# A new prelude, half of batch zero's stack on GpSimd's queue, and the output bias by a product with ones

## The chip, the cores and the metric

The kernel runs on 1 core of a Trainium2 chip. The metric is the device time of one execution in microseconds (us). PE is TensorE, DVE is VectorE, ACT is ScalarE, POOL is GpSimd, and SP is SyncE, which here only issues DMAs.

## The reference

A block of a transformer over x of 8 batches x 256 tokens x 128 columns, all fp32. Linear attention with 16 heads of 8 columns and 128 random features, then a mixture of 8 experts of which each token uses 2:

```
xn  = layernorm(x); q, k, v = split(xn @ W_qkv.T)
q_p, k_p = elu(q_h @ proj_h) + 1, elu(k_h @ proj_h) + 1        # per head h: 8 -> 128 features
attn = (q_p @ (k_p.T @ v)) / (q_p @ sum(k_p) + 1e-8)
x   = x + attn @ W_out.T + b_out
h   = gelu(layernorm(x) @ w1[e] + b1[e]) @ w2[e] + b2[e]         # top 2 experts e of the token
x   = x + sum over its experts of softmax weight * h
```

## The kernel before

Each engine has its own program; they are tied by semaphores alone, and the order on each engine is written by hand.

**Prelude.** x is 16 tiles of 128 tokens (two a batch), taken in four chunks of four tiles. For a chunk, DVE makes the statistics (`stats_of`), POOL the reciprocal root (an add and a power), DVE the normalized rows (`norm_of`, four instructions, L602), PE transposes them (`xnT_of`, L1199), ACT copies them out of PSUM, PE makes q and k (`qk_of`, L1207) and v (`v_of`, L1215), ACT rounds q and k to `qk_hi` (L1041) and DVE keeps the rest in `qk_lo` (`lo_of`, L608). The projection of the features comes by a DMA of 768 KB; ACT rounds it into `proj_st` (L1051) and DVE adds its low part (L630). PE begins with WARM_UP products of zeros (L1191).

**The stack.** The feature product contracts over 97 rows: 32 of `qk_hi`, 32 of `qk_lo`, 32 of `qk_hi` again, and a row of ones (row 96), which with a row of ones in `proj_st` brings the +1. `stack` has two buffers (even and odd batch) of four groups. SP copies the rows for a batch with twelve DMAs of 64 KB (`stack_batch`, L357), three a group; for batch 0 each group has its own semaphore `stack_first[g]`. POOL sets row 96 of both buffers by memset (L464).

**Attention.** For each of 8 batches, 16 steps u: a feature product (k side for u under 8, L1242, two steps a group; then q side, L1246), ACT's exponential (L1095) and DVE's min and max (L896). PSUM has four banks for features, so PE can be four steps ahead of DVE. Between them PE places the rounds for k.T v (`kv_round`, L1254, u from 4), those for the batch's attention (`attn_round`, L1261, at u 15 of the batch and u 2, 3, 4 of the next one), transposes, and the output product of the batch before (`y_of`, L1283, at u 14; of the last batch after the loop). DVE adds that to x (`x1_of`, L666). Before that POOL has added the output bias to all of x, once, in batch 0 (L551). Normalization for the experts, routing and sending rows to DRAM (POOL's indirect DMAs, L538) are laid over the later batches. In batches 0 to 4 the experts' weights are split into high and low parts by ACT and POOL.

**Experts.** 23 blocks of rows, listed on the chip: SP loads weights and rows by expert, PE makes the up and down products (L1419 to L1436), POOL scatters the results (L583), and at the end they are gathered and stored.

Of the kernel before, what the change touches and what calls it, by code (L numbers as in the profile page):

```python
# [33 lines left out]
WARM_UP = 3  # L34
# [30 lines left out]
def build(nc, x, wqkvT, proj3, woT, bout, wr, wcat, b1, b2, ident, upper, cvec, dest, xg, y2, out):  # L65
    with ExitStack() as ctx:
# [6 lines left out]
        def sem(name):  # L73
            return ctx.enter_context(nc.semaphore(name))
# [4 lines left out]
        bout_s = sb("bout_s", [P, D])  # L79
        proj_st = sb("proj_st", [KS, H * F], F32R)  # L80
# [138 lines left out]
        ones_set = sem("ones_set")  # L219
        projw_in = sem("projw_in")  # L220
# [11 lines left out]
        xb_done = sem("xb_done")  # L232
# [104 lines left out]
        def _(sp):  # L337
# [6 lines left out]
            sp.dma_start(proj_raw, proj3).then_inc(projw_in, 16)  # L344
            for k in range(2):
                sp.dma_start(w_raw[:, k, :, :], wcat[ORDER[k]]).then_inc(w_in[k], 16)
# [4 lines left out]
            def stack_batch(b):  # L351
                k = b % 2
                for g in range(G):
                    there = stack_first[g] if b == 0 else stack_in[k]
                    rows = slice(32 * g, 32 * g + 32)
                    for at, src in ((0, hi_v), (32, lo_v), (64, hi_v)):
                        sp.dma_start(st_f[at:at + 32, k, g, :, :], src[rows, :, b, :]).then_inc(there, 16)  # L357
# [89 lines left out]
        def _(pool):  # L447
# [6 lines left out]
            pool.wait_ge(fill_set, 1)  # L454

# [6 lines left out]
            pool.wait_ge(ln_rstd, CH)  # L462
            for k in range(2):
                pool.memset(st_f[96:97, k].rearrange("p g s n -> p (g s n)"), 1.0).then_inc(ones_set, 1)  # L464
                pool.wait_ge(ones_set, k + 2)
            pool.memset(v_z[:], 0.0).then_inc(pool_set, 1)
            pool.memset(kv_z[:], 0.0).then_inc(pool_set, 1)
# [73 lines left out]

            v_z_of(0)
            for b in range(B):
                if b >= 2:
                    norm_of(b - 2)
                if b + 1 < B:
                    v_z_of(b + 1)
                if b == 0:
                    pool.wait_ge(consts_in, 16 * CONSTS)
                    pool.wait_ge(ln_xn, T)  # L550
                    pool.tensor_tensor(x_all[:], x_all[:],  # L551
                                       bout_s[:].rearrange("p (o d) -> p o d", o=1).to_broadcast((P, T, D)),
                                       ALU.add).then_inc(xb_done, 1)
                if b < HI_ON_ACT:
                    w_lo_of(b)
                if 1 <= b < HI_ON_ACT - 1:
                    w_hi_of(b + 4)
                    w_lo_of(b + 4)
                if b == 5:
                    send(0, 0)  # L560
                    send(0, 1)
                if b == 6:
                    send(1, 0)
                if b == 7:
                    send(1, 1)
# [22 lines left out]
        def _(dve):  # L588
# [23 lines left out]
            dve.memset(ones_b[:], 1.0).then_inc(ones_done, 1)  # L612
            dve.memset(taken_upto[:], 0.0)
# [3 lines left out]
            stats_of(0)  # L617
            dve.wait_ge(x_in[1], 16)
            stats_of(1)
            norm_of(0)  # L620
# [270 lines left out]
            for b in range(B):  # L891
                for u in range(U):
# [20 lines left out]
                    if b >= 1 and u == 15:  # L913
                        if b == 1:
                            dve.wait_ge(xb_done, 1)
                        x1_of(b - 1)
# [271 lines left out]
        def _(pe):  # L1188
            pe.wait_ge(zeros_set, 1)
# [45 lines left out]
            pe.wait_ge(ones_set, 3)  # L1235
# [44 lines left out]
            def y_of(b):  # L1280
                pe.wait_ge(attnT_sb, b + 1)
                for j in range(TPB):
                    mm = pe.matmul(mix_ps[:, j * D:(j + 1) * D], attnT[:, j * P:(j + 1) * P], woT_s[:],  # L1283
                                   start=True, stop=True)
# [231 lines left out]
```

## Time and profile before

| | |
|---|---|
| timed runs | 290.87, 288.87, 283.60 us, median 288.87 |
| profiled execution | 286.73 us, of which the span (first to last instruction) is 284.9 |
| mean granted TensorE clock in it | 0.848 of 2.4 GHz |
| busy share of the span | PE 84%, DVE 73%, ACT 60%, POOL 51% |
| instructions | 6214, of them PE 1913 products with as many weight loads |

The times that the rows give are of the one profiled execution. An fp32 product of PE shows as two instructions. A time in brackets behind a row is how long the engine stood idle ahead of it, with what ended that; "issue" is a wait for nothing that the profile shows.

### The profile page before, as it was taken

The page shows a single profiled execution, that of the slowest core. Times are in us where ns is not written, and L with a number is a line of the kernel's source. Part 1 is how long each engine was busy: PE and PEld are TensorE (multiplying, and loading weights), DVE is VectorE, ACT ScalarE, POOL GpSimd, SP SyncE. Part 2 cuts the span into 40 slices and gives each one's busy share as a digit, 9 for nine tenths or more (in the row PEclk, how much of TensorE's full clock was granted, in tenths as well). Part 3 has the DMA queues.
Part 4 walks back from the last instruction along what each step waited for, and adds up shares of the span by engine and source line. Part 5 has one row for each costly group of instructions (what it writes and reads, how often), then busy time and mean ns, then how long its engine had stood idle before and what let it go on. Part 6 is the DMA issues. An engine that isn't in the chain of part 4 may idle for free.

```text
span 284.9 us, 6214 instructions
## 1 busy us (share of the span) xinstructions
PE 238.6 (84%) x1913; PEld 169.4 (59%) x1913; DVE 206.8 (73%) x581; ACT 170.1 (60%) x402; POOL 145.9 (51%) x177
## 2 busy tenths in 40 slices
PE   7669999999999985999996241979999999996670
PEld 2346555565747452366364131879999999896470
DVE  3788898989899964856568658677877777665246
ACT  1265888989897755446454030297777777665410
POOL 5499403576675473404830664607755556567300
PEclk9799999999999996555569555599999999999565
DMA  6924314535631321300000165647665555440066
GB/s 207 256 78 104 81 28 105 174 81 193 162 110 48 92 62 52 93 3 19 28 30 0 39 257 153 206 153 269 239 219 206 211 193 204 170 169 0 16 217 228
DMA packets 25744, 36.70 MB, mean 129 GB/s; under 512 B 4728, under 2 KB 20100, under 8 KB 25617
## 3 DMA queue, kind: packets, MB, share of 16 engines
q1 hardware_dynamic: 22768, 31.55, 35.2%
q0 software_dynamic: 2368, 4.24, 4.3%
q10 hardware_dynamic: 576, 0.53, 0.5%
q8 instruction: 16, 0.26, 0.4%
q14 instruction: 16, 0.12, 0.2%
HBM read 11.47 MB, written 7.13 MB: 65 GB/s over the span
## 4 chain that ended last, share of the span: by engine, by line
PE 69%; DVE 7%; issue 6%; ACT 6%; DMA 5%; SPq 4%; another core or an unknown queue 1%; DVEq 0%; ACTq 0%
PE feat_ps L1242 10%; PE kv_ps L1254 9%; PE feat_ps L1246 6%; PE at_ps L1261 6%; PE mix_ps L1434 5%; PE at_ps L1434 4%; PE feat_ps L1419 4%; PE feat_ps L1421 4%; DMA feats<-proj 3%; PE feat_ps L1420 3%; ACT exps L1095 2%; PE at_ps L1436 2%; PE mix_ps L1270 2%; PE feat_ps L1463 2%; PE mix_ps L1436 2%
## 5 line engine op out<-in xcount | busy, mean ns | idle before, releaser
L896 DVE SCALAR_TENSOR_TENSOR feats<-exps,feat_ps 128x512 f32<-128x512 f32 x128 | 85.4, 679 | 22.1 <-ACT exps L1095 15.1
L1095 ACT ACTIVATE exps<-feat_ps 128x512 f32<-128x512 f32 x128 | 75.1, 607 | 32.5 <-PE feat_ps L1242 16.3
L583 POOL DMA_INDIRECT y<-exps,tag x42 | 47.4, 1130 | 39.6 <-DVE tag L989 29.2
L538 POOL DMA_INDIRECT xg<-xn,posu x32 | 32.0, 1000 | 35.7 <-issue 23.5
L1169 ACT ACTIVATE feats<-feat_ps,b_blk 128x256 f32<-128x256 f32 (+1 forms) x92 | 35.2, 491 | 10.0 <-PE feat_ps L1421 4.4
L1242 PE MATMUL feat_ps<-proj_st,stack 97*128 97x512 f32 x64 | 33.9, 560 | 1.8 <-DVE feats L896 1.1
L982 DVE TENSOR_TENSOR qk_lo<-feats,qk_hi 128x512 fp32r<-128x512 f32 (+1 forms) x46 | 30.0, 652 | 5.4 <-ACT qk_hi L1176 4.2
L1246 PE MATMUL feat_ps<-stack,proj_st 97*128 97x256 f32 x128 | 32.6, 348 | 0.0
L1254 PE MATMUL kv_ps<-feats,v_z 128*32 128x128 f32 x512 | 30.3, 314 | 0.0
L1419 PE MATMUL feat_ps<-qk_hi,stack 128*128 128x256 f32 (+1 forms) x92 | 28.0, 304 | 1.9 <-DVE qk_lo L968 1.7
L1421 PE MATMUL feat_ps<-qk_hi,stack 128*128 128x256 f32 (+1 forms) x92 | 26.8, 291 | 0.2 <-issue 0.2
L1434 PE MATMUL mix_ps<-w,qk_hi 128*128 x88 | 22.7, 345 | 4.9 <-DVE exps L997 4.6
L1420 PE MATMUL feat_ps<-qk_lo,stack 128*128 128x256 f32 (+1 forms) x92 | 26.8, 291 | 0.0
L1261 PE MATMUL at_ps<-feats,kv_z 128*32 128x256 f32 x256 | 23.1, 443 | 3.5 <-issue 1.9
L1242 PEld LDWEIGHTS feat_ps<-proj_st,stack 97*128 97x128 f32 x64 | 12.9, 210 | 21.8 <-DVE feats L896 12.3
L1246 PEld LDWEIGHTS feat_ps<-stack,proj_st 97*128 97x128 f32 x128 | 21.2, 212 | 4.5 <-issue 4.1
L1434 PE MATMUL at_ps<-w,qk_hi 128*128 x80 | 20.1, 337 | 0.8 <-issue 0.6
L1434 PEld LDWEIGHTS mix_ps<-w,qk_hi 128*128 128x128 f32 x88 | 17.1, 194 | 5.2 <-issue 5.2
L1419 PEld LDWEIGHTS feat_ps<-qk_hi,stack 128*128 128x128 f32 x92 | 18.5, 201 | 2.8 <-issue 2.7
L1436 PE MATMUL mix_ps<-w,qk_lo 128*128 x88 | 19.9, 226 | 0.0
L1254 PEld LDWEIGHTS kv_ps<-feats,v_z 128*32 128x32 f32 x512 | 11.6, 116 | 13.8 <-issue 9.5
L1420 PEld LDWEIGHTS feat_ps<-qk_lo,stack 128*128 128x128 f32 x92 | 18.6, 202 | 0.1
(192 smaller groups left out, 477.4 us busy)
## 6 DMA issues: line engine op xcount, KB each, us to landing
stack<-w SPq DMA_DIRECT2D x23, 512.0 KB
w_raw<-wcat SPq DMA_DIRECT2D x8, 512.0 KB, 4.6
stack<-qk_hi SPq DMA_DIRECT2D x64, 64.0 KB, 2.0
v_all<-xg SPq DMA_DIRECT2D x19, 130.0 KB
stack<-qk_lo SPq DMA_DIRECT2D x32, 64.0 KB, 2.0
feats<-y SPq DMA_DIRECT2D x4, 512.0 KB, 5.3
out<-x_all SPq DMA_DIRECT2D x4, 256.0 KB, 2.1
feats<-proj SPq DMA_DIRECT2D x1, 768.0 KB, 9.9
```

Of the source, the lines that this page charges most:

```text
L583: pool.indirect_dma_start(out=y2, out_offset=bass.IndirectOffsetOnAxis(tag_u[:, k % MS, j, 0:1], 0), in_=y_out[s][:, j, :], in_offset=None ...
L896: dve.scalar_tensor_tensor(out=feats[:, u % FR, :], in0=exps[:, u % RING, :], scalar=1.0, in1=feat_ps[:, u % RING, :], op0=ALU.min, op1=AL ...
L1095: act.activation(exps[:, u % RING, :], feat_ps[:, u % RING, :], ACT.Exp, bias=-1.0).then_inc(exp_done, 1)
L1169: act.activation(gel[k % GS][:, c // 2, half], feat_ps[:, 2 * (k % 2) + c // 2, half], ACT.Gelu_apprx_tanh, bias=b1_blk[:, k, c:c + 1]).th ...
L1242: mm = pe.matmul(feat_ps[:, bank, :], stack[0:KS, k, g, 1, j * P:(j + 1) * P], proj_st[:, g * 512:(g + 1) * 512], start=True, stop=True)
L1246: mm = pe.matmul(feat_ps[:, bank, (h % 2) * N:(h % 2 + 1) * N], proj_st[:, h * F:(h + 1) * F], stack[0:KS, k, h // HG, 0, :], start=True, ...
L1254: mm = pe.matmul(kv_ps[32 * h:32 * h + 32, (g // 2) * F:(g // 2 + 1) * F], v_z[:, k, j, HG * g + h, :], feats[:, u, h * F:(h + 1) * F], st ...
L1261: mm = pe.matmul(at_ps[32 * h:32 * h + 32, (g // 2) * N:(g // 2 + 1) * N], kv_z[:, HG * g + h, :], feats[:, 2 * g + h // 2, (h % 2) * N:(h ...
L1419: pe.matmul(dst, w[:, 0, lhs], x_hi[k % WS][:, 0:n], start=True, stop=False)
L1420: pe.matmul(dst, w[:, 0, lhs], x_lo[k % WS][:, 0:n], start=False, stop=False)
L1421: mm = pe.matmul(dst, w[:, 1, lhs], x_hi[k % WS][:, 0:n], start=False, stop=True)
L1434: pe.matmul(y_ps[k % 2][:, j, :], gel_hi[k % GS][:, c // 2, at], w2_v[:, e, c, :], start=(c == 0), stop=False)
```

## The change

1. SP copies row 96 of `stack` from `proj_st`'s row of ones (two DMAs of 8 KB, new semaphore `ones_in`), in place of POOL's two memsets; PE waits for them ahead of the first feature.
2. SP issues groups 0 and 1 of batch 0's stack, and POOL groups 2 and 3 (six DMAs, ahead of `v_z_of(0)`).
3. POOL's memset of `v_z` comes before the statistics' powers, that of `kv_z` after the first of them.
4. DVE normalizes chunk 0 before it makes the statistics of chunk 1; WARM_UP is 5 instead of 3.
5. POOL's add of the bias to x, and DVE's wait for it, are gone. `y_of` adds the bias: for each of its two products a second one, of a row of ones and row 0 of the bias.

```
-WARM_UP = 3
+WARM_UP = 5
...
             sp.dma_start(proj_raw, proj3).then_inc(projw_in, 16)
+            sp.wait_ge(ones_set, 1)
+            for k in range(2):
+                sp.dma_start(st_f[96:97, k].rearrange("p g s n -> p (g s n)"),
+                             proj_st[96:97, :].bitcast(F32)).then_inc(ones_in, 16)
...
-                for g in range(G):
+                for g in range(G // 2 if b == 0 else G):
...
             pool.wait_ge(fill_set, 1)
+            pool.memset(v_z[:], 0.0).then_inc(pool_set, 1)
...
-            pool.wait_ge(ln_rstd, CH)
-            for k in range(2):
-                pool.memset(st_f[96:97, k].rearrange("p g s n -> p (g s n)"), 1.0).then_inc(ones_set, 1)
-                pool.wait_ge(ones_set, k + 2)
-            pool.memset(v_z[:], 0.0).then_inc(pool_set, 1)
-            pool.memset(kv_z[:], 0.0).then_inc(pool_set, 1)
+                if c == 0:
+                    pool.memset(kv_z[:], 0.0).then_inc(pool_set, 1)
...
+            hi_0 = qk_hi[:].bitcast(F32)[:, :, 0:N]
+            lo_0 = qk_lo[:].bitcast(F32)[:, :, 0:N]
+            pool.wait_ge(hi_done, 1)
+            pool.wait_ge(lo_done, 1)
+            for g in range(G // 2, G):
+                rows = slice(32 * g, 32 * g + 32)
+                for at, part_src in ((0, hi_0), (32, lo_0), (64, hi_0)):
+                    pool.dma_start(st_f[at:at + 32, 0, g, :, :], part_src[rows]).then_inc(stack_first[g], 16)
             v_z_of(0)
...
-                if b == 0:
-                    pool.wait_ge(consts_in, 16 * CONSTS)
-                    pool.wait_ge(ln_xn, T)
-                    pool.tensor_tensor(x_all[:], x_all[:],
-                                       bout_s[:].rearrange("p (o d) -> p o d", o=1).to_broadcast((P, T, D)),
-                                       ALU.add).then_inc(xb_done, 1)
...
+            dve.memset(ones_f[:], 1.0).then_inc(zeros_set, 1)
...
             stats_of(0)
+            norm_of(0)
             dve.wait_ge(x_in[1], 16)
             stats_of(1)
-            norm_of(0)
...
-                        if b == 1:
-                            dve.wait_ge(xb_done, 1)
...
-            pe.wait_ge(zeros_set, 1)
+            pe.wait_ge(zeros_set, 2)
...
-            pe.wait_ge(ones_set, 3)
+            pe.wait_ge(ones_set, 1)
+            pe.wait_ge(ones_in, 32)
...
-                    mm = pe.matmul(mix_ps[:, j * D:(j + 1) * D], attnT[:, j * P:(j + 1) * P], woT_s[:],
-                                   start=True, stop=True)
+                    pe.matmul(mix_ps[:, j * D:(j + 1) * D], attnT[:, j * P:(j + 1) * P], woT_s[:],
+                              start=True, stop=False)
+                    mm = pe.matmul(mix_ps[:, j * D:(j + 1) * D], ones_f[:], bout_s[0:1, :], start=False, stop=True)
```

## Rows read from the trace of the kernel before

**Rows 1.** The page: granted clock in 40 slices; chain by engine; a DMA form
```profile
PEclk9799999999999996555569555599999999999565
...
PE 69%; DVE 7%; issue 6%; ACT 6%; DMA 5%; SPq 4%; another core or an unknown queue 1%; DVEq 0%; ACTq 0%
...
stack<-qk_hi SPq DMA_DIRECT2D x64, 64.0 KB, 2.0
```

**Rows 2.** The chain that ended last, prelude: start us, us, what
```profile
23.33 0.89 PE mix_ps L1215 x8
24.22 1.72 PE feat_ps L1207 x4
25.96 0.47 PE feat_ps L1242
```

**Rows 3.** Timeline of the prelude: start us, us, engine, line, count, idle before
```profile
8.70 0.63 PE L1199 MATMUL x_ps<-ident_s,feats 128*128 128x128 f32 x4 [1.77 <-DVE feats L602]
...
13.15 1.90 ACT L1051 CAST proj_st<-feats 96x2048 fp32r<-96x2048 f32 x1 [3.20 <-DMA feats<-proj]
...
13.62 1.09 DVE L602 TENSOR_SCALAR feats<-x_all,mv,rstd 128x128 f32<-128x128 f32 x4
...
15.20 3.66 POOL L464 MEMSET stack<- 1x2048 f32 x2
...
17.12 3.77 DVE L602 TENSOR_SCALAR feats<-x_all,mv,rstd 128x128 f32<-128x128 f32 x4
...
18.51 1.01 ACT L1041 CAST qk_hi<-feat_ps 128x1024 fp32r<-128x1024 f32 x1 [1.11 <-PE feat_ps L1207]
...
20.95 0.66 PE L1199 MATMUL kv_ps<-ident_s,feats 128*128 128x128 f32 x4 [1.59 <-DVE feats L602]
...
21.55 3.05 POOL L480 COPY v_z<-v_all 128x128 f32<-128x128 f32 x4
...
22.06 2.39 DVE L630 TENSOR_TENSOR proj_st<-feats,proj_st 32x2048 fp32r<-32x2048 f32 x1
...
24.48 1.23 DVE L608 TENSOR_TENSOR qk_lo<-feat_ps,qk_hi 128x1024 fp32r<-128x1024 f32 x1
```

**Rows 4.** Timeline, 24 to 32 us: the last stack DMA of batch 0, the bias, feature 4
```profile
24.53 1.24 SPq L357 DMA_DIRECT2D stack<-qk_hi  x2
24.57 4.55 POOL L551 TENSOR_TENSOR x_all<-x_all,bout_s 128x2048 f32<-128x2048 f32 x1
...
31.44 0.69 PE L1242 MATMUL feat_ps<-proj_st,stack 97*128 97x512 f32 x1
```

**Rows 5.** Timeline at 164 us: DVE normalizing beside an indirect DMA of POOL
```profile
161.67 0.97 POOL L538 DMA_INDIRECT xg<-xn,posu  x1 [0.31 <-issue]
...
164.14 1.11 DVE L779 TENSOR_SCALAR xn<-x_all,mv,rstd 128x128 f32<-128x128 f32 x4 [0.26 <-POOL rstd L572]
164.31 1.15 POOL L538 DMA_INDIRECT xg<-xn,posu  x1 [0.20 <-issue]
```

**Rows 6.** Timeline: weight loads behind y_of (batches 3 and last), DVE behind last y_of
```profile
66.93 0.19 PEld L1242 LDWEIGHTS feat_ps<-proj_st,stack 97*128 97x128 f32 x1 [0.31 <-DVE feats L896]
...
152.95 1.02 PEld L1261 LDWEIGHTS at_ps<-feats,kv_z 128*32 128x32 f32 x24 [1.71 <-DVE feats L896]
...
160.39 0.42 DVE L666 TENSOR_TENSOR x_all<-mix_ps,x_all 128x256 f32<-128x256 f32 x1 [1.72 <-issue]
```

**Rows 7.** The chain, attention: batch starts (L1242 x3), and y_of in batch 6
```profile
53.49 0.97 PE feat_ps L1242 x3
...
66.39 1.03 PE feat_ps L1242 x3
...
130.46 1.05 PE mix_ps L1283 x4
...
132.96 1.58 PE feat_ps L1242 x3
```

**Rows 8.** Windows: length, busy of PE, PEld, DVE, ACT, POOL, clock, DMA share, GB/s
```profile
105.00:110.00 5.00, 2.26 (x16) 1.20 (x16) 2.18 (x5) 1.73 (x5) 3.83 (x4) 0.94 0.16 53
```

**Rows 9.** Timeline at 107 us, ACT
```profile
107.17 0.60 ACT L1095 ACTIVATE exps<-feat_ps 128x512 f32<-128x512 f32 x1 [1.96 <-PE feat_ps L1246]
```

More of the change, by code:

```diff
@@ L79, in build @@
         bout_s = sb("bout_s", [P, D])
+        ones_f = sb("ones_f", [1, P])
         proj_st = sb("proj_st", [KS, H * F], F32R)
@@ L219, in build @@
         ones_set = sem("ones_set")
+        ones_in = sem("ones_in")
         projw_in = sem("projw_in")
@@ L231, in build @@
         ln_xn = sem("ln_xn")
-        xb_done = sem("xb_done")
         xnT_ps = sem("xnT_ps")
```

## The prediction

> **What bounds the kernel now.** I read the page first. The chain that ended last is on PE for 69% of the span [rows 1], so an instruction added on PE is likely to cost its time, and one taken from another engine may be worth nothing. The line of the granted clock has a second message: it stands near 1 (2.4 GHz) through the first five batches, at 0.5 (1.2 GHz) around slices 15 to 19, and is back after that.
>
> Then the chain in order of time and the timeline, for the prelude. The features' projection lands at 13.1 us (ScalarE idle until then), ScalarE converts it in 1.90 us, then comes the first qk chunk [rows 3]. From 20.95 PE runs without a pause to the first feature at 25.96 [rows 2]. Ahead of 20.95 stands what is odd: four normalizing instructions of DVE took 1.09 us for chunk 2, and 3.77 us for chunk 3, beside two memsets of one row of `stack` on POOL (3.66 us) and the rest of POOL's memsets; PE idled 1.59 us for them [rows 3].
>
> **The change, part by part.** *Prelude, DVE.* The memsets of `stack` go (a copy by DMA takes their place), that of `v_z` moves ahead of the statistics, that of `kv_z` behind the first power. POOL's memsets are then nearly all done before 17.1 us, so normalizing chunk 3 should take 1.09 instead of 3.77: 2.68 us less on DVE. That isn't the gain; I follow what is late next. DVE's `lo_of(1)` waits for ScalarE's qk_hi of chunk 1, which runs from 18.51 for 1.01 us and does not move, as it hangs on the projection's landing. So `lo_of(1)` (1.23 us, as each of them) runs 19.52 to 20.75, the projection's low part 2.39 us to 23.15, and `lo_of(2)`, for which the first feature waits, to 24.4; now it ends at 25.71 [rows 3]. On PE the 1.59 us of idle time before 20.95 can go, and qk_of(3) then ends at 24.35. Both routes give a first feature at 24.6 instead of 25.96: **-1.35 us**. The bounds: -1.6, if the first feature follows PE fully, and -0.3, if POOL's new DMAs slow the normalization by 1 us.
>
> *Prelude, the rest.* Chunk 0 is normalized before the statistics of chunk 1, and two more warm-up products (four matmul instructions) run before PE can take it. Now chunk 0's transposes start at 8.70, 1.77 us after PE's last work, and ScalarE, busy with the projection until 15.05, takes qk chunk 0 only then [rows 3]. qk_of(0) costs 1.72 us at full clock [rows 2] and twice that at half, so it may start as late as 11.6 without loss: whatever these edits win or lose is covered, by 3 us and more. If that cover were gone, the two products would cost their own time, 1.7 us at full clock and 3.4 at half. The kv_z memset comes at the moment at which DVE can start on chunk 0. The Trainium skill, page "SBUF — State Buffer", section "Who interferes with whom", says that a GpSimd instruction and a VectorE tensor_scalar in a two-port mode exclude each other for a whole instruction, whoever starts first. The 3.77 us row agrees, and by that rule the moved kv_z memset works against the early norm_of(0), under the same cover.
>
> *The queues.* SP gets two more DMAs (8 KB each) behind the projection's, and a wait for a memset that POOL does at the very start. Behind them on SP stand w_raw, the constants and the stack. SP is idle before its first stack DMA at 17.3, so nothing behind moves later. SP issues twelve stack DMAs for batch 0; the last starts at 24.53 [rows 4] and lands in 2.0 us [rows 1], at 26.5. PE is at feature 4, which asks for group 2, at 31.44 [rows 4], and asks for group 3 two features later. Giving six of them to POOL therefore brings **0**: the transfers are covered by 5 us, and by 3.6 after the shift above. Batch 1's twelve end some 3.7 us earlier; now they are through by 35, and feature 0 of batch 1 is after 40.
>
> On POOL six DMAs go in ahead of v_z_of(0). The nearest price is that of an indirect DMA there, 0.97 us and 0.3 between two [rows 5]: 7.6 us from 17.2 to 24.8. Then v_z_of(0), two copies of 0.76 [rows 3], done by 26.5; kv_round(0) asks for it after feature 4, at 30.1 after the shift. The cover is 3.6 us; if it were gone, each further us would count in full. From below, they cost what SP needs for one, 0.62.
>
> Do they slow chunk 3, since both start at the end of `lo_of(0)`? The nearest rows [rows 5] are four DVE instructions of the same shape beside POOL's DMA: 1.11 us for the four, 1.15 for the DMA (0.97 before). The delay is POOL's and DVE pays nothing; I take 0 and keep 1.0 us, one whole DMA, as the other end. The Trainium skill, page "DMA: Bandwidth & Descriptors", section "SWDGE vs HWDGE vs iDMA", says that GpSimd writes such descriptors through SBUF state from which VectorE can lock it out. By that, groups 2 and 3 come up to 1.1 us later, and the sum stays.
>
> *The bias.* POOL's add over all of x (4.55 us from 24.57, [rows 4]) goes, and with it DVE's wait at the end of batch 1, 20 us after the add is over. PE waits for neither, and POOL's next work waits for ScalarE's conversions of the weights in batch 0: **0**.
>
> *The product with ones.* Each y_of gets two more products, and as an fp32 one shows as two matmul instructions with their weight loads, that is four instructions. In v_of eight such cost 0.89 us on the chain [rows 2], 0.111 each, loads included: 0.44 us a batch at full clock and 0.89 at half. The contraction over one row streams as many columns, so I take no less. The whole of y_of on the chain, four instructions, is 1.05 at half clock [rows 7]: the upper price. Where does it lie on the path?
> - Batches 1, 2, 4: after y_of PE issues feature 15, a round, two features of the next batch, and then waits 0.31 us for DVE [rows 6]. Feature 14, on which that DVE work hangs, is ahead of y_of. So 0.13 us is left of 0.44: 0.4 us in all.
> - Batch 3, with routing steps on DVE, and batch 5, with the hold-up below: I take PE to stand idle for longer than 0.44 just after: 0.
> - Batch 6 runs at half clock and PE is busy throughout: 0.89.
> - Batch 7: PE waits 1.71 us for DVE after it [rows 6]: 0.
> - The last one, after the loop, is at half clock; DVE stands 1.72 us idle until it is done [rows 6], and then makes the block list for which SP waits: 0.89.
>
> Together **+2.2 us**; the bounds are +0.9 (only the last) and +4.4 (all of it: 6 x 0.44 and 2 x 0.89).
>
> **Sum.** The profiled execution took 286.73 us (span 284.9 and 1.8 around it). -1.35 + 2.2 = +0.85: **287.6 us**. The median of the timed runs is 288.87, 0.7% above the profiled one, and they reach from 283.60 to 290.87, so a change of under 2% (5.7 us) is about what can't be told from none. From the terms' bounds alone: -1.6 + 0.9 = -0.7 and -0.3 + 4.4 = +4.1, so 286.0 to 290.8; with the spread of the runs, 283 to 292.
>
> **The rivals.** *A, the low clock stays away.* In the window from 105 us PE falls to 2.26 busy of 5 us [rows 8]; ScalarE idles 1.96 us before an exponential whose product PE had done [rows 9]. Then the granted clock goes to 0.5. Two batches at full clock begin 12.9 us apart (53.49, 66.39); from the begin of batch 7, at 132.96, to the last rounds at 152.95 it is 20.0 [rows 6, 7], and batch 6 before it, all at half clock, is longer still, some 23 by my estimate (1.58 for its three first features where 0.97 and 1.03 stand at full clock, over the 12.9). Without the low stretch about 17 us are won: 270 us. For it: I see no cause of the hold-up in the code, so a shift of 1 us may break it. Against: the work beside which it stands (POOL's sends) is untouched, and all four executions lie within 2.5%, so it is likely in each. A low stretch of half the length gives 279. I take 0.12 for the first and 0.10 for the second.
>
> *B, slower: POOL's DMAs bring that hold-up into the prelude.* It stands beside eight DMAs of POOL. If the six new ones from 17.2 on do the same to the chain of ScalarE, DVE and PE, the price is 2.7 us (5 less 2.26) for such a window, up to twice that, say 5; and if the clock falls as there, qk_of(2), v_of(2) and qk_of(3) take twice their 4.3 us (1.72 + 0.89 + 1.72). 287.6 + 5 + 4.3 = 297. It decides from the point where an instruction of ScalarE or DVE between 17.2 and 25 starts over 1.5 us after its producer has ended. Against it: the same kind of DMA stands beside DVE's four at full speed [rows 5]. 0.14.
>
> *C, all of the product counts, and DVE's relief does not*: +4.1, 290.8, within 2%. 0.09.
>
> *D, PE's clock is low in the prelude.* It is now for a part of the second slice [rows 1], while qk_of(0) runs, and back before qk_of(1). If with the new order it is low when qk_of(1) runs, that takes 3.4 instead of 1.7 us: +1.7, within 2% again and in the forecast's range. 0.05.
>
> **Chances.** Forecast, with C and D, 0.64; A 0.22; B 0.14. Faster by over 2%: 0.21 (nearly all of A). Slower by over 2%: 0.14. Within: 0.65. The forecast's own range is 283 to 292; taking in the shorter low stretch and most of B, 278 to 296.
>
> **What would show it.** The four instructions for chunk 3 at about 1.1 us, near 17.1; the first feature near 24.6; groups 2 and 3 of batch 0 issued by POOL with nobody waiting for them; y_of with eight matmul instructions and 0.44 us more; less of PE's 0.31 us wait for DVE early in a batch; the low stretch still at about 109 to 147; the last y_of 0.9 us longer. Wrong, if that stretch is gone, moved or of another length, or if the features start later than 25.96.

## The result

| | before | changed |
|---|---|---|
| median of ten runs each, same chip | 287.23 us (282.45 to 293.23) | 301.63 us (294.15 to 305.23) |
| profiled execution | 286.73 us, span 284.9 | 295.95 us, span 293.9 |

By the medians that is +14.4 us or 5.0%; the ratio of the two is 1.044 with an interval of 1.033 to 1.055. I forecast 287.6 us, at most 296. (A ratio with an interval compares the undisturbed runs of both kernels, a median is over all its runs, so the two need not coincide.)

First the page of the changed kernel: the granted clock in 40 slices, then the chain by engine and by line.

```profile
PEclk9999999999999975899957555799998999995685
...
PE 76%; DVE 5%; ACT 4%; DMA 4%; issue 4%; SPq 3%; another core or an unknown queue 2%; POOL 0%; POOLq 0%; DVEq 0%
PE feat_ps L1246 8%; PE kv_ps L1258 7%; PE feat_ps L1250 7%; PE at_ps L1265 7%; PE mix_ps L1439 5%; PE at_ps L1439 5%; PE feat_ps L1424 5%; PE feat_ps L1426 5%; PE feat_ps L1425 4%; PE mix_ps L1289 3%; PE mix_ps L1287 3%; PE mix_ps L1194 3%; DMA feats<-y 2%; ACT exps L1098 2%
```

Against [rows 1], PE's share of the chain went from 69% to 76%, and L1289, the product with ones, is in the list with 3% of the span. The low clock sits elsewhere and is shorter: this execution lost time although its clock was the better one (0.867 against 0.848).

The prelude's timeline, the answer to [rows 3]:

```profile
10.93 1.90 ACT L1054 CAST proj_st<-feats 96x2048 fp32r<-96x2048 f32 x1 [0.69 <-DMA feats<-proj]
...
14.91 1.11 DVE L606 TENSOR_SCALAR feats<-x_all,mv,rstd 128x128 f32<-128x128 f32 x4
...
15.72 0.82 POOL L551 DMA_DIRECT2D stack<-qk_hi  x1 [1.55 <-DVE qk_lo L612]
16.54 0.59 POOL L551 DMA_DIRECT2D stack<-qk_lo  x1
...
18.59 2.28 DVE L635 TENSOR_TENSOR proj_st<-feats,proj_st 32x2048 fp32r<-32x2048 f32 x1
18.67 0.56 POOL L551 DMA_DIRECT2D stack<-qk_hi  x1
19.20 2.54 POOL L482 COPY v_z<-v_all 128x128 f32<-128x128 f32 x4
...
22.39 0.47 PE L1246 MATMUL feat_ps<-proj_st,stack 97*128 97x512 f32 x1 [0.48 <-DVE qk_lo L612]
```

Chunk 3 is normalized in 1.11 us (3.77 before) beside POOL's first DMAs of the stack, which cost POOL 0.82 us once and some 0.55 then. The first feature comes at 22.39 instead of 25.96. Not all of that is the change's: the projection landed 2.2 us earlier in this execution (ScalarE takes it at 10.93, not 13.15; in the runs below at 11.25 to 13.72, with either prelude). From ScalarE's copy to the first feature it is 11.46 us, against 12.81: **-1.35 us**.

Then the chain (start us, us, what) through y_of of batch 1, and the starts of two batches:

```profile
48.44 0.46 PE mix_ps L1287 x2
48.90 0.41 PE mix_ps L1289 x2
49.31 0.42 PE mix_ps L1287 x2
49.73 0.41 PE mix_ps L1289 x2
50.14 0.43 PE feat_ps L1250 x2
50.58 0.57 PE at_ps L1265 x8
51.15 0.90 PE feat_ps L1246 x3
...
65.18 0.89 PE feat_ps L1246 x3
```

y_of takes 1.70 us and the feature behind it 0.43. The same place in a kernel without the product (e10 below):

```profile
48.73 0.68 PE mix_ps L1287 x4
49.42 0.24 PE feat_ps L1250 x2
49.66 0.57 PE at_ps L1265 x8
50.23 0.97 PE feat_ps L1246 x3
```

0.68 and 0.24. So the product cost 1.02 us in y_of and 0.19 more behind it, not 0.44. Two batches begin 14.03 us apart (51.15, 65.18) where it was 12.90 [rows 7].

Batch 5, at POOL's train of eight indirect DMAs, in the timeline and as a window (length, busy of PE, PEld, DVE, ACT and POOL, clock):

```profile
104.55 0.51 PE L1250 MATMUL feat_ps<-stack,proj_st 97*128 97x256 f32 x2 [0.28 <-issue]
...
107.63 0.60 ACT L1098 ACTIVATE exps<-feat_ps 128x512 f32<-128x512 f32 x1 [2.34 <-remote]
...
109.33 0.97 POOL L540 DMA_INDIRECT xg<-xn,posu  x1 [0.30 <-issue]
111.88 0.37 ACT L1118 COPY kvT<-kv_ps 128x256 f32<-128x256 f32 x1 [3.65 <-remote]
...
112.31 0.69 PE L1368 MATMUL kv_ps<-ident_s,kvT 128*128 128x128 f32 x2 [7.25 <-ACT kvT L1118]
```

```profile
105.00:110.00 5.00, 0.06 (x1) 0.00 (x0) 1.38 (x2) 0.89 (x2) 3.78 (x5) 0.66 0.16 53
```

PE stands for 7.25 us in one piece, and is busy 0.06 of five microseconds, where it was 2.26 [rows 8]. ScalarE's waits inside the train are put down to no engine ("remote"): the hold-up got longer.

The last y_of, at half clock:

```profile
159.77 0.80 PE L1287 MATMUL mix_ps<-woT_s,attnT 128*128 128x128 f32 x2 [0.46 <-ACT attnT L1071]
...
160.49 0.79 PE L1289 MATMUL mix_ps<-bout_s,ones_f 1*128 1x128 f32 x2
...
162.77 0.42 DVE L671 TENSOR_TENSOR x_all<-mix_ps,x_all 128x256 f32<-128x256 f32 x1 [3.46 <-PE mix_ps L1289]
```

DVE waits 3.46 us for it, against 1.72 [rows 6]: +1.74.

Not all of the 9.0 us between the two spans is the change's. From this instruction of DVE to the end, where no edit of the change lies, it took 131.1 us here (162.77 to 293.9) and 124.5 before (160.39 to 284.9); in all twenty profiles this part takes 121 to 132 us, with the product and without.

### The profile page after: what moved, and what is told of

Read it like the earlier page. It is cut to its first block, busy times and chain, and to the rows that moved or that the text cites. A ratio compares the mean times of both kernels' runs of the same rounds, so it can differ in the third digit from the quotient of the medians.

```text
span 293.9 us, 6284 instructions
## 1 busy us (share of the span) xinstructions
PE 245.4 (84%) x1949; PEld 178.8 (61%) x1949; DVE 204.4 (70%) x582; ACT 170.8 (58%) x402; POOL 138.8 (47%) x180
## 4 chain that ended last, share of the span: by engine, by line
PE 76%; DVE 5%; ACT 4%; DMA 4%; issue 4%; SPq 3%; another core or an unknown queue 2%; POOL 0%; POOLq 0%; DVEq 0%
PE feat_ps L1246 8%; PE kv_ps L1258 7%; PE feat_ps L1250 7%; PE at_ps L1265 7%; PE mix_ps L1439 5%; PE at_ps L1439 5%; PE feat_ps L1424 5%; PE feat_ps L1426 5%; PE feat_ps L1425 4%; PE mix_ps L1289 3%; PE mix_ps L1287 3%; PE mix_ps L1194 3%; DMA feats<-y 2%; ACT exps L1098 2%
## 5 line engine op out<-in xcount | busy, mean ns | idle before, releaser
L587 POOL DMA_INDIRECT y<-exps,tag x42 | 45.8, 1091 | 48.7 <-DVE tag L992 39.0
L540 POOL DMA_INDIRECT xg<-xn,posu x32 | 31.8, 993 | 32.0 <-issue 24.5
L1424 PE MATMUL feat_ps<-qk_hi,stack 128*128 128x256 f32 (+1 forms) x92 | 29.7, 323 | 3.4 <-DVE qk_lo L971 2.5
L1250 PE MATMUL feat_ps<-stack,proj_st 97*128 97x256 f32 x128 | 30.8, 331 | 0.3 <-issue 0.3
L1246 PE MATMUL feat_ps<-proj_st,stack 97*128 97x512 f32 x64 | 29.8, 502 | 0.5 <-DVE qk_lo L612 0.5
L1426 PE MATMUL feat_ps<-qk_hi,stack 128*128 128x256 f32 (+1 forms) x92 | 28.1, 306 | 1.6 <-issue 1.6
L1258 PE MATMUL kv_ps<-feats,v_z 128*32 128x128 f32 x512 | 27.1, 283 | 0.0
L1439 PE MATMUL mix_ps<-w,qk_hi 128*128 x88 | 24.1, 362 | 0.3 <-issue 0.3
L1424 PEld LDWEIGHTS feat_ps<-qk_hi,stack 128*128 128x128 f32 x92 | 20.0, 217 | 5.5 <-issue 5.5
L1439 PE MATMUL at_ps<-w,qk_hi 128*128 x80 | 22.8, 370 | 0.4 <-issue 0.2
L1250 PEld LDWEIGHTS feat_ps<-stack,proj_st 97*128 97x128 f32 x128 | 19.5, 195 | 5.4 <-issue 4.6
L1426 PEld LDWEIGHTS feat_ps<-qk_hi,stack 128*128 128x128 f32 x92 | 19.9, 216 | 1.1 <-issue 1.0
L1441 PE MATMUL at_ps<-w,qk_lo 128*128 x80 | 19.1, 239 | 0.0
```

The source lines that it names most:

```text
L587: pool.indirect_dma_start(out=y2, out_offset=bass.IndirectOffsetOnAxis(tag_u[:, k % MS, j, 0:1], 0), in_=y_out[s][:, j, :], in_offset=None ...
L1246: mm = pe.matmul(feat_ps[:, bank, :], stack[0:KS, k, g, 1, j * P:(j + 1) * P], proj_st[:, g * 512:(g + 1) * 512], start=True, stop=True)
L1250: mm = pe.matmul(feat_ps[:, bank, (h % 2) * N:(h % 2 + 1) * N], proj_st[:, h * F:(h + 1) * F], stack[0:KS, k, h // HG, 0, :], start=True, ...
L1258: mm = pe.matmul(kv_ps[32 * h:32 * h + 32, (g // 2) * F:(g // 2 + 1) * F], v_z[:, k, j, HG * g + h, :], feats[:, u, h * F:(h + 1) * F], st ...
L1424: pe.matmul(dst, w[:, 0, lhs], x_hi[k % WS][:, 0:n], start=True, stop=False)
L1426: mm = pe.matmul(dst, w[:, 1, lhs], x_hi[k % WS][:, 0:n], start=False, stop=True)
```

## The experiments

All times of a batch below are from DVE's first feature of one batch to that of the next. They repeat from kernel to kernel within a few hundredths of a us as long as the clock is full, and carry more than the medians, which move by some per cent with the clock. "Without" is a kernel without the product with ones, the stretch "1 to 5" four batches.

| kernel | 1 to 5 | 5 to 6 | 6 to 7 | median, us | before on that chip |
|---|---|---|---|---|---|
| before | 52.69 | 18.98 | 21.00 | | |
| changed | 56.54 | 24.50 | 15.20 | 301.63 | 287.23 |
| e1 product alone | 58.03 (a) | 24.53 | 24.65 | 304.66 | 290.06 |
| e2 without | 52.70 | 19.59 | 13.86 | 279.37 | 290.06 |
| e3 product of 128 rows | 53.47 | 23.18 | 13.60 | 288.66 | 290.06 |
| e4 bias ahead of the wait | 53.99 | 23.19 | 13.96 | 290.29 | 290.06 |
| e5 as e2 | 52.69 | 19.53 | 22.30 | 282.89 | 284.21 |
| e6 e5, stack by SP alone | 52.67 | 17.99 | 18.68 | 289.91 | 284.21 |
| e7 e5, train split | 52.67 | 17.02 | 13.35 | 284.18 | 284.21 |
| e8 changed, train split | 56.52 | 19.66 | 16.90 | 288.51 | 284.21 |
| e9 changed again | 56.55 | 24.50 | 24.66 | 299.93 | 287.05 |
| e10 changed, no bias | 52.64 | 19.99 | 22.62 | 284.09 | 287.05 |
| e11 changed, SP alone | 58.08 (a) | 24.26 | 16.98 | 296.24 | 287.05 |
| e12 bias in pieces, train split | 52.66 | 20.02 | 13.57 | 283.16 | 287.05 |
| e13 e10, train later | 52.67 | 19.66 | 20.48 | 289.88 | 290.36 |
| e14 changed, train later | 56.55 | 19.73 | 22.55 | 295.15 | 290.36 |
| e15 no product in y_of(4) | 58.06 (a) | 22.46 | 21.81 | 297.44 | 290.36 |
| e16 no product in y_of(3) | 57.29 (a) | 21.20 | 15.88 | 299.17 | 290.36 |
| e17 as e12 | 52.70 | 16.77 | 13.34 | 276.49 | 283.10 |
| e18 e17, whole train | 52.67 | 18.49 | 18.79 | 285.98 | 283.10 |

(a) with 3.4 us of half clock in it, which cost 1.5 us. In 6 to 7, a figure over 20 us is a batch at half clock throughout, or in e15 for the greater part (mean clock 0.60).

### Which half of the change: e1 and e2

e1 is the kernel before with only the product of `y_of` (POOL's add and DVE's wait gone with it); e2 is the changed kernel with them back and no product:

```
-                    pe.matmul(mix_ps[...], attnT[...], woT_s[:], start=True, stop=False)
-                    mm = pe.matmul(mix_ps[...], ones_f[:], bout_s[0:1, :], start=False, stop=True)
+                    mm = pe.matmul(mix_ps[...], attnT[...], woT_s[:], start=True, stop=True)
```

> The kernel before, changed only in the bias: POOL's add of it to x gone, the two products with a row of ones in y_of. Theory S (each change of the number of contracted rows, 128 to 1 and back, costs PE about 0.2 us): as in the changed kernel, batches 1 to 4 start 14.0 to 14.2 us apart instead of 13.1 (DVE's first feature of each batch), y_of takes 1.7 us on the chain instead of 0.61, the last batch's x + y comes 2.4 us later than the rest of the shift; the first feature stays at 26.0. Slower by 2.5 to 4.5%, 294 to 300 us. Rival P (the loss comes from the new prelude and the queues, not from the product): batches 13.1 to 13.3 us apart, within 1%.

> The changed kernel with the old bias: POOL adds it to x in batch 0, y_of has two products again. Theory S: the first feature at 22.4 instead of 26.0, batches 13.1 us apart, so 2.5 to 4 us faster than before, 0.9 to 1.4%. Rival Q (the earlier start is given back, because hold-ups at 105 us and the clock that falls there set the time): same as before within 1%, with features started 3.6 us earlier and a longer hold-up or low stretch in the profile.

e1: 304.66 us against 290.06 (four runs, from 289.85 to 314.87), the whole loss and the batches of 14.1 us; I had expected 294 to 300. e2: 279.37 against 290.06, ratio 0.971 [0.937, 1.004], and the batches of before. The loss is the product's. Over four batches with no low clock, 56.54 - 52.69 = 3.85: 0.96 us each.

### Why the product costs 1.0 and not 0.44: e3 and e4

e3 lets the same product contract over 128 rows (a tile of 1/128 and all rows of the bias); e4 puts one product of 256 columns ahead of the wait for `attnT`, before both W_out products:

```
-        ones_f = sb("ones_f", [1, P])
-                    mm = pe.matmul(..., ones_f[:], bout_s[0:1, :], start=False, stop=True)
+        ones_f = sb("ones_f", [P, P])
+                    mm = pe.matmul(..., ones_f[:], bout_s[:], start=False, stop=True)
```

> The changed kernel, but the bias product contracts over 128 rows (all rows of the bias, which are equal, by a tile of 1/128), so PE never changes the number of rows inside y_of. Theory S: each added pair of instructions takes 0.22 us instead of 0.41, y_of 1.05 us on the chain, batches 13.2 to 13.5 us apart; 5 to 8 us faster than the changed kernel. Rival T (it is the adding onto a region of PSUM just written, or the count of instructions, that costs): 0.41 per pair as in the changed kernel, batches 14.0 apart.

> The changed kernel, but one product of a row of ones with the bias for both halves (256 columns) opens the accumulation ahead of the wait for ScalarE's copy of attn, and the two products with W_out follow. Theory S: two changes of the row count instead of four, part of it in PE's wait of up to 0.35 us: batches 13.3 to 13.6 us apart, 4 to 6 us faster than the changed kernel. Rival T: the products with W_out now add onto what was just written, and the order doesn't help: 0.41 per pair, batches 13.7 to 14.0 apart.

The chain of e3 through y_of and the next feature, and that of e4:

```profile
48.77 0.46 PE mix_ps L1287 x2
49.23 0.22 PE mix_ps L1289 x2
49.45 0.22 PE mix_ps L1287 x2
49.68 0.22 PE mix_ps L1289 x2
49.90 0.24 PE feat_ps L1250 x2
```

```profile
51.22 0.62 PE mix_ps L1286 x2
51.85 0.64 PE mix_ps L1290 x4
52.49 0.24 PE feat_ps L1250 x2
```

Over 128 rows a product costs the 0.22 us that I had counted; over one row it and whatever follows it take 0.41. It isn't the product that is dear but the **change of the number of rows**, some 0.19 us each time, and the changed kernel makes four in a row: 128 to 1, to 128, to 1, and to 97 in the next feature (0.43 instead of 0.24; from 128 to 97 there is none). Two products of 0.22 and four changes of 0.19 are 1.20, and 1.02 + 0.19 was measured. Rival T is out: e3 adds onto the same regions with as many instructions. e4 has two and costs 0.33 us a batch; e3 has none and costs 0.20, with the small cover that I had counted on. From batch 5 to 6 both still take 23.2 us; that is taken up below. The Trainium skill, "TensorEngine Tiling (Array Packing)", has modes of 128, 64 and 32 rows ("Tiling Modes") and says under "Key Properties" that a change of mode, not of tile, drains TensorE. The rows agree, if one row goes in another mode than 97 and 128, which no row names, and they give the price. My forecast did not weigh this rule.

### The queue split and POOL's add: e5, e6, e11

e5 repeats e2. e6 is e5, and e11 the changed kernel, with all twelve copies of batch 0's stack on SP:

```
-                for g in range(G // 2 if b == 0 else G):
+                for g in range(G):
...
-            for g in range(G // 2, G):
-                rows = slice(32 * g, 32 * g + 32)
-                for at, part_src in ((0, hi_0), (32, lo_0), (64, hi_0)):
-                    pool.dma_start(st_f[at:at + 32, 0, g, :, :], part_src[rows]).then_inc(stack_first[g], 16)
```

> The changed kernel without the product (POOL's bias add and DVE's wait for it restored), run a second time as the base of the three kernels beside it. Both theories: as its first run, 0.96 to 0.98 of the kernel before; batches 13.1 us apart, 19 to 20 us from batch 5 to 6. If its ratio comes out at 1.00, the first one was chance, and the prelude is worth only the 1.35 us read from the trace.

> As the base, but SP issues all twelve copies of batch 0's stack again and POOL none. Theory Q0 (the queue split is worth nothing, as nobody waits for groups 2 and 3 before 28 us): the same time as the base within 0.5%, the first feature at the same distance (11.4 to 11.5 us) from ScalarE's copy of the projection, the last copy of the stack started near 24 us and landed before PE asks for group 2. Rival Q1 (the split pays): a feature of batch 0 waits for its group, 1 to 3 us, and the batches after come later by as much. Rival Q2 (POOL's six copies cost): with them gone v_z is ready 4 us earlier and DVE's chunk 3 or the first round of batch 0 starts earlier; up to 1 us faster.

> The changed kernel, but SP issues all twelve copies of batch 0's stack. Here POOL has no add over all of x, so that the queue's worth stands by itself. Theory Q0 (worth nothing of its own; the loss seen when it was undone beside POOL's add came from that add, which then fell on VectorE's low part of the projection): that low part takes 2.3 us, POOL's four copies of v_z are done by the time it starts, and the time is that of the changed kernel within what can be told. Rival Q1 (the split pays through PE's groups 2 and 3): a wait of PE for a stack group in batch 0, and 1 to 3 us more.

e11: first feature 11.45 us after ScalarE's copy (11.46 with the split), no wait for a group, 296.24 us against 299.93 of its base: the split is worth nothing, **Q0**. e5: 282.89 against 284.21, ratio 1.006 [0.997, 1.015], so the 0.97 of e2 was partly luck, and the 1.35 us of the prelude do not show in the whole time. But e6 lost 2 us in the prelude (first feature 13.58 us after ScalarE's copy), through neither theory. Its ratio to the kernel before is 1.039 [1.017, 1.062], more than these 2 us explain; 1.7 more lie between its first feature and batch 1, where the clock was low for 3.4 us, and the rest is open. Its timeline, and then that of e5 at the same place:

```profile
18.73 4.55 POOL L553 TENSOR_TENSOR x_all<-x_all,bout_s 128x2048 f32<-128x2048 f32 x1 [0.51 <-DVE feats L604]
...
21.03 4.40 DVE L632 TENSOR_TENSOR proj_st<-feats,proj_st 32x2048 fp32r<-32x2048 f32 x1
```

```profile
21.07 2.28 DVE L640 TENSOR_TENSOR proj_st<-feats,proj_st 32x2048 fp32r<-32x2048 f32 x1
...
24.20 4.52 POOL L561 TENSOR_TENSOR x_all<-x_all,bout_s 128x2048 f32<-128x2048 f32 x1
```

Without its six DMAs POOL comes to its add of the bias earlier, and DVE's low part of the projection beside it takes 4.40 us instead of 2.28. e7 (below) shows the worst: there the clock was low while `qk_of(1)` ran (my rival D; 3.06 us instead of 1.98), DVE came late, and nothing of its work went on beside the add:

```profile
21.84 7.19 DVE L641 TENSOR_TENSOR proj_st<-feats,proj_st 32x2048 fp32r<-32x2048 f32 x1
22.36 4.52 POOL L563 TENSOR_TENSOR x_all<-x_all,bout_s 128x2048 f32<-128x2048 f32 x1
```

7.19, and the first feature at 30.54. The Trainium skill, "SBUF — State Buffer", section "Who interferes with whom", says that a VectorE instruction with two inputs in SBUF contends with a GpSimd instruction that reads SBUF; the three rows agree (2.28, 4.40, 7.19), and in e6 and e7 alike DVE's instruction ends 2.15 us after POOL's add has ended. So the add that I priced at 0 was 0 where it fell in the profile [rows 4], by 0.1 us: it began at 24.57, when that low part had ended at 24.45.

### The hold-up in batch 5: e7, e8, e13 to e16

With a product it takes 24.5 us from batch 5 to 6 (e9), without one 20.0 (e10), both with the clock low from 12 to 14 us into the batch, and the product's own cost at that clock explains 2 us of that (e15 below). e7 (from e5) and e8 (from the changed kernel) cut the train of eight indirect DMAs into four and four:

```
             for b in range(B):
+                if b == 5:
+                    send(0, 0)
                 if b >= 2:
                     norm_of(b - 2)
...
                 if b == 5:
-                    send(0, 0)
                     send(0, 1)
```

> As the base, but POOL sends the first four of the eight tiles of batch 5 ahead of its normalization in that batch, so that the train of eight indirect DMAs becomes four and four, some 5 us apart and the first earlier. Theory H (the train of POOL's indirect DMAs is what makes the handovers between ScalarE, DVE and PE late in batch 5): the late handovers (over 1.5 us) stand beside the two shorter trains, and the distance from batch 5 to 6 falls from 19.6 to 15 to 18 us; with it the low clock is shorter or moves, -2 to -6 us in all. Rival R (the train only happens to stand there; something else at 100 us, such as fetching instructions or an engine's own code, holds the engines up): the gaps stay at the same place in the program and the distance at 19 to 20 us.

> The changed kernel with its product, and the same split of POOL's train. Theory H with S (the product costs 1.0 us a batch, and besides makes the hold-up of the train longer by some 4 us): the distance from batch 5 to 6 falls from 24.5 to 17 to 20 us, and the time by 3 to 6 us against the changed kernel. Rival R: 24 us from batch 5 to 6 as before, and the time of the changed kernel, 1.04 of the kernel before.

With the product the way from batch 5 to 6 fell from 24.50 to 19.66 us. Without it 17.02 stands against 19.53, but there the clock was low from 12 us into the batch; with the whole train and the clock full nearly to the end it is 17.99 (e6), so that the split is worth 1 us. The late handovers moved with the halves of the train. So the train is what holds the engines up (**H**), and it costs more in a kernel with the product. The whole time followed less well: e7, from which I expected 2 to 6 us less, has 284.18 against 282.89 of e5 (its prelude lost 6 us to POOL's add in the profile), and e8 is 1.5% above the kernel before by the medians, the changed kernel 5.0% on its chip. e13 (no bias) and e14 (with the product) put four chained memsets of a spare tile ahead of the train; e15 and e16 leave the product out of one y_of:

```
+                    for i in range(4):
+                        pool.memset(pad[:], 0.0).then_inc(pad_set, 1)
+                        pool.wait_ge(pad_set, i + 1)
                     send(0, 0)
                     send(0, 1)
```

```
+                    mm = pe.matmul(mix_ps[...], attnT[...], woT_s[:], start=True, stop=(b == 4))
+                    if b != 4:
+                        mm = pe.matmul(mix_ps[...], ones_f[:], bout_s[0:1, :], start=False, stop=True)
```

> The changed kernel without the product (the bias is left out of the result) and with four chained memsets of a spare tile on POOL ahead of the train of batch 5, so that it starts about 1 us later. Phase theory: other handovers fall into the train, and the way from batch 5 to 6 changes from 20.0 us by more than 1 us, up or down, though nothing else is changed. Rival (the train only costs by its length, wherever it starts): 19 to 21 us, as without the delay.

> The changed kernel with its product, and the same delay of some 1 us ahead of the train. Phase theory: the way from batch 5 to 6 is no longer 24.5 us but differs by over 1 us, likely shorter, with PE's one gap of 7.4 us broken up. Rival: 24 to 25 us again, with the gap of over 7 us.

> The changed kernel without the product in y_of(4), which PE issues in batch 5 (the bias is left out for batch 4). Phase theory: the gap of 7.4 us stands as before, as it lies ahead of that y_of; the way from batch 5 to 6 is 24.5 less 0.5 to 1.5 us of the product itself. Rival (this product makes the hold-up longer): about 20 us.

> The changed kernel without the product in y_of(3), which PE issues at the end of batch 4 (the bias is left out for batch 3). Phase theory: batch 5 begins as in a kernel without a product, the same handovers fall into the train as there (PE gaps of 2.3, 1.4 and 1.5 to 2.4 us instead of one of 7.4), and the way from batch 5 to 6 is 20 to 21 us. Rival: 24.5 us as in the changed kernel.

PE's waits for `kvT` in e10, e3, e15 and e16, and the train of e14 with ScalarE's longest wait:

```profile
102.84 0.44 PE L1367 MATMUL kv_ps<-ident_s,kvT 128*128 128x128 f32 x2 [2.11 <-issue]
```

```profile
109.53 0.69 PE L1368 MATMUL kv_ps<-ident_s,kvT 128*128 128x128 f32 x2 [7.67 <-ACT kvT L1118]
```

```profile
116.12 0.69 PE L1369 MATMUL kv_ps<-ident_s,kvT 128*128 128x128 f32 x2 [7.68 <-ACT kvT L1118]
```

```profile
111.36 0.44 PE L1369 MATMUL kv_ps<-ident_s,kvT 128*128 128x128 f32 x2 [3.53 <-issue]
```

```profile
103.88 1.15 POOL L542 DMA_INDIRECT xg<-xn,posu  x1 [0.96 <-POOL pad L567]
...
113.01 0.97 POOL L542 DMA_INDIRECT xg<-xn,posu  x1 [0.30 <-issue]
114.04 0.60 ACT L1103 ACTIVATE exps<-feat_ps 128x512 f32<-128x512 f32 x1 [3.41 <-PE feat_ps L1251]
```

Without the product that PE issues after the gap (e15) the gap stays, 7.68 us; without the one at the end of batch 4 (e16) it is halved and the way is 21.20 us, just above the 20 to 21 expected. e15's 22.46 is lower than the 23.0 to 24.0 expected: the clock is low there, and the one product costs 24.50 - 22.46 = 2.04 us. And the train 1.7 us later into the batch (it starts 7.24 us after DVE's first feature instead of 5.53) brings the kernel *with* the product from 24.50 to 19.73; PE's wait for `kvT` is 0.58 us there.

So it is phase. The train itself starts 5.5 us after DVE's first feature with the product and without; what moves against it is PE. In e2, e5, e10 and e16 PE has to wait for `kvT` from 9.66 us on and stands 2.0 to 3.5 us; in the changed kernel, e1, e3, e4, e9, e11 and e15 it waits from 9.94 to 10.42 on and stands 6.3 to 7.7 us. A product that costs 0.20 us a batch is enough for that (e3, 23.18 us), so this part of the loss does not hang on the price of the row change. The kernel before and e6, where SP issues all copies, come to the same product at 9.6 us and do not wait, while e2, e5 and e10 do. That is one place where the gain of the new prelude may go; it is not shown.

e13 missed its line: without the product the same delay moved the way by 0.33 us (19.66), where I expected over 1, and PE's idle time from batch 5 to 7 is 5.9 us with it and 5.4 without. Why the delay does so little here, and *why* handovers between ScalarE, DVE and PE take 1.4 to 3.9 us beside these DMAs, stays open; no row names it.

### The versions without the product: e9, e10, e12, e17, e18

e9 is the changed kernel again, e10 the same without any bias. e12 has the new prelude, the train split as in e7, and POOL's add in pieces:

```
+                pool.tensor_tensor(x_b[:, b, :]..., x_b[:, b, :]..., bout_s[:]..., ALU.add).then_inc(xb_done, 1)
...
             def x1_of(b):
                 dve.wait_ge(y_mm, b + 1)
+                dve.wait_ge(xb_done, b + 1)
```

> The changed kernel unaltered, a second time, as the base of the three beside it. All theories: 1.03 to 1.05 of the kernel before; 14.1 us from batch to batch, 24 us from batch 5 to 6, and the last product of y_of 2.4 us later than without the product.

> The changed kernel without the two products with ones, and without any other addition of the output bias: the bias is left out of the result. It is the changed kernel less the product alone, and beside the earlier kernels with POOL's add it shows what that add is worth. Theory S (the product is the whole loss: 1.0 us in each of the batches 1 to 4, 4 to 5 in batch 5, 2.4 in the last y_of): 10 to 14 us faster than the changed kernel, 0.96 to 1.00 of the kernel before, batches 13.1 us apart. The forecast's reading (the product costs 0.13 us in most batches): 2 to 3 us faster than the changed kernel. On POOL's add: the first feature to batch 1 takes 15.7 us as with it; no collision of POOL's add with VectorE's low part of the projection can occur.

> The new prelude and the split queue without the product; POOL adds the bias in eight pieces of two tiles, one per batch behind its other work (0.6 us each, estimated as an eighth of 4.55), so that no long instruction of POOL can fall on VectorE's low part of the projection; and the train of eight indirect DMAs in batch 5 cut into four and four. Theory (S, H and the port): first feature 11.4 us after ScalarE's copy of the projection, batches 13.1 us apart, 17 us from batch 5 to 6 at full clock; 0.96 to 0.99 of the kernel before. Rival: the pieces slow VectorE's features by 0.6 us a batch, as many small collisions instead of one: batches 13.3 to 13.7 us apart, 1.00 or more.

> The kernel with the new prelude, the bias in eight pieces on POOL and the train cut into four and four, in a longer comparison. Theory: 0.975 to 1.00 of the kernel before by medians, since only the prelude (1.35 us) and some of the hold-up are won, and the clock's share varies more from execution to execution than either. Rival (the cut train keeps the clock high): 0.95 or less.

> The same with the train of eight whole again. Theory: 20 us from batch 5 to 6 as in the kernels without a product, and a time 0 to 3 us above the one with the cut train. Rival (cutting the train is worth nothing, the low clock takes it back): the same time within what can be told.

e9 lost as before, 299.93 us, ratio 1.043 [1.010, 1.076]. e10: 284.09, so the product costs 15.8 us by these medians; by the ratios, 1.043 and 1.008 [0.989, 1.026], it is some 3.5% or 10 us. e12: 283.16 against 287.05 of before; its ratio, 1.006 [0.990, 1.022], says no difference. In the longer comparison (12 runs of it, 19 of before) e17, the same kernel, has 276.49 (269.09 to 281.19) against 283.10 (276.06 to 288.35), 2.3% less by the medians, and e18, with the whole train, 285.98, a ratio of 1.026 [1.014, 1.038] to the kernel before: slower than it. The two are 9.5 us apart where I expected at most 3, although e18's batch 5 took only 18.49 us where I expected 20. Part of that difference is the clock, whose mean was 0.859 to 0.908 in the twelve runs of e17 and 0.842 to 0.878 in the six of e18; whether the split raises it, these two samples can't settle, as e12, the same program as e17, was no better than e10. So the new prelude without the product is not shown to be faster than the kernel before: 1.006 in e5 and e12, 1.026 in e18, less only in e2 and e17. The pieces of the bias (0.73 us each, not 0.6) collide with nothing: 13.2 us a batch. Two profiles of this one program show what is left to chance. e12's clock line, then e17's:

```profile
PEclk9999999999999955998566555799999999999555
```

```profile
PEclk9999999999999999999777555799999999999765
```

and the window ahead of the place where e12's clock fell, and e17's at the same place:

```profile
92.00:97.00 5.00, 3.75 (x43) 1.65 (x43) 3.39 (x9) 1.47 (x3) 3.98 (x6) 1.00 0.56 154
97.00:111.00 14.00, 13.87 (x86) 9.24 (x86) 8.51 (x18) 8.31 (x18) 7.08 (x12) 0.51 0.11 33
```

```profile
91.50:96.50 5.00, 4.41 (x48) 1.85 (x48) 3.36 (x9) 1.50 (x3) 3.98 (x6) 1.00 0.56 155
96.50:110.50 14.00, 11.91 (x117) 6.86 (x116) 10.89 (x37) 11.05 (x25) 7.09 (x12) 1.00 0.22 60
```

Both stand beside the first half of the train. In e12 PE was busy 3.75 us of the five ahead, then ran at half clock, fully busy, for 14 us; in e17 it was busy 4.41 of five and the clock stayed. The first took 20.02 us from batch 5 to 6, the second 16.77.

## Why the prediction was wrong

- **The failed step: the price of the product with ones, and its cover.** I took 0.44 us from eight instructions that all contract over 128 rows [rows 2] and wrote that one row "streams as many columns, so I take no less", without asking whether one row costs more. It is 1.02 in y_of and 0.19 behind it. The 0.31 us of idle time of [rows 6] was there, but it hid only some 0.25 of 1.21, so 0.96 us a batch was left where I had 0.13. Batch 3, which I had put at 0 for its routing steps, paid like the others (14.24 against 13.14 us). Batch 7, also at 0, was not free: in e9, at full clock, PE waits 0.84 us for DVE behind y_of where it was 1.23 before, so only 0.39 us were hidden there and some 0.8 paid.
- **At half clock**: batch 6 cost 2.04 us (24.66 against 22.62, e9 and e10, both at half clock throughout), not 0.89, and in the pair e14 and e13 2.07 (22.55 against 20.48); the last y_of 1.74, not 0.89.
- **Batch 5**: not 0 but 4.5 us (24.50 against 19.99). I took PE to stand idle there anyway. It does, but how long depends on which handover falls into POOL's train: of 24.50 us PE is idle for 7.54 in e9, and for 5.40 of 19.99 in e10. The other 2.0 us are the product itself, issued behind the hold-up at half clock (e15). That was the largest single term. Rival A had this sensitivity ("a shift of 1 us may break it") with the sign of a gain; a shift can also make it longer.
- The sum as the runs have it: 3.9 + 4.5 + 2.0 + 1.7 = 12.1, less 1.35 for the prelude, is +10.8 us (11.6 with batch 7), within the interval (3.3% to 5.5% of 287.2 us is 9.5 to 15.9). What stands between that and the +14.4 of the medians I can't assign; the clock moves single runs by as much, and so does the part behind the attention, which took 121 to 132 us. Even my upper bound for the product, +4.4, was the whole of it at the wrong price.
- **The prelude was right**: -1.35 us in the forecast and in the trace (11.46 against 12.81 us), with chunk 3 at 1.11 and the new DMAs of POOL harmless. Of the two routes it was DVE's that decided: PE waits 0.48 us for `qk_lo` ahead of the first feature. By PE's alone my numbers give 24.35, not 24.6. Rival D was seen in e4 and e7, 1.5 and 1.1 us.
- **The queue split at 0 was right** for the features of batch 0 (e11). Removing POOL's add at 0 was right for the profiled execution and incomplete as a statement: the add cost 2 us in e6 and some 5 in e7, where it fell on DVE's low part.
- Rival B (the hold-up in the prelude) did not occur in any profile. Rival A's gain did not come with the change: its profile has the clock low from 106.6 us on for 13.7 us and again later, which is moved and of another length, one of my signs of being wrong. In e7 and e17, with the train cut and no product, batches 5 and 6 ran wholly at full clock, and took 30.4 and 30.1 us where it was 40.0; in e12, the same program as e17, the clock fell. The first low stretch from batch 5 on was 3.4 us long in e17 and 54.6 in e5. And I read [rows 1] too short: the clock was not simply back after slice 19, it is low again in slices 22 to 25 and at the end.

## What to carry to other kernels

A price is only as good as its row's shape: before costing a small product by a big one, compare the number of contracted rows of its neighbours, and count each change of the number of rows (here 0.19 us, four per y_of) on both sides of it. An add on an idle engine that costs nothing in one profile can cost microseconds when it shifts; look at what of the neighbour it would lie beside (e6, e7). And where a stretch is already held up by something unnamed, treat its length as depending on phase in both directions, and try a delay or a cut before believing either.

## What was not expected of the hardware

- Alternating products over 128 rows and over one row cost 0.41 us a pair instead of 0.22; a product over 97 rows behind one over 128 costs nothing extra (0.24), behind one over a single row 0.43.
- POOL's plain DMA of 32 rows costs its engine 0.82 us for the first and some 0.55 for the next, less than its indirect ones (0.97 and 0.3 between two).
- POOL's four copies of v_z take 1.01 us alone (e6) and 2.54 beside DVE's low part of the projection (changed kernel); DVE's part takes 2.28 then, undisturbed.
- Beside a train of POOL's indirect DMAs ScalarE or DVE once waited 2.2 to 3.9 us, in each of the twenty profiles; two trains of four cost less than one of eight (some 17 against 18 us without the product, 19.7 against 24.5 with it).
